# Identity products in TensorE's waits, and bias products with 128 rows, in an eight-core kernel of four attention and four feed-forward layers

### Which function is being tuned?

```python
x = _layernorm(x + _L0_attn_ref(x, ...))   # softmax attention
x = _layernorm(x + _L0_ffn_ref(x, ...))    # product keys: top 8 of 32 x 32 experts, 8 heads
x = _layernorm(x + _L1_attn_ref(x, ...))   # chunked linear ("lightning") attention, 16 heads
x = _layernorm(x + _L1_ffn_ref(x, ...))    # gelu experts, top 3 of 15
x = _layernorm(x + _L2_attn_ref(x, ...))   # attention with forget gates, 16 heads
x = _layernorm(x + _L2_ffn_ref(x, ...))    # silu experts, top 2 of 8
x = _layernorm(x + _L3_attn_ref(x, ...))   # linear attention of normalized q and k
x = _layernorm(x + _L3_ffn_ref(x, ...))    # one mixture of 8 task weights for each batch

# in _L3_attn_ref, where the biases of the change are:
qkv = (x @ qkv_w + qkv_b).reshape(b, n, 3, H, D)
q = _l2norm(q); k = _l2norm(k)
kv = jnp.einsum('bhnd,bhne->bhde', k, v)
out = jnp.einsum('bhnd,bhde->bhne', q, kv)
```

### What does the change do?

`keep_clock` multiplies the bf16 identity with itself, repeated to 512 columns, `count` times, into a bank that isn't in use at that time. It is called at seven places: twice ahead of the heads of the product keys and after the third head of each of their tiles but the last, once for each group in the lightning layer, ahead of both pairs of the linear layer's second group, between its transposes back and forth, and in the last layer ahead of the product that waits for the mean. That makes 60 such products in all. The bias products of the linear layer multiply a 128-row matrix that is one in its first row and zero elsewhere with the biases, which were already on all 128 partitions; GpSimd sets that matrix a layer earlier. In the lightning layer a semaphore for the cleared state is dropped, and VectorE waits for GpSimd's first sum, which comes after the clearing on that engine.

```diff
--- before.py
+++ after.py
@@ -158,6 +158,11 @@
 
         return self.linear.yT if self.apart(n) else self.yT
 
+    def keep_clock(self, pe, bank, count):
+
+        for _ in range(count):
+            pe.matmul(self.bank[bank], self.identb, bc(self.identb, 1, 4), start=True, stop=True)
+
     def norm_pe_back(self, pe, n):
 
         pe.wait_ge(self["y_ready"], n + 1)
@@ -441,7 +446,7 @@
 
     EARLY = ALL_NT - GT
     TURN = 4
-    GATE = 0
+    GATE, BLOCK = 0, 2
     OUT, Y, BACK, STATS, APPLY, FORTH = 8 * GT + 4, 8 * GT + 14, 8 * GT + 15, 8 * GT + 16, 8 * GT + 17, 8 * GT + 18
 
     DVE_STEPS = ((0,), (1,), (), (2,), (), (3,), (4, 5))
@@ -557,6 +562,9 @@
         pe.wait_ge(net["p_cast"], 1)
         self.sim_pe(pe, 0)
         self.sim_pe(pe, 1)
+        pe.wait_ge(net["tables_made"], 2)
+        pe.wait_ge(net["p_gelu"], 4)
+        net.keep_clock(pe, 0, 4)
         for i in range(self.FIRST, self.DOWNS):
             self.down_pe(pe, i)
             if self.sim_after(i):
@@ -565,6 +573,7 @@
         pe.wait_ge(net["p_gelu"], self.DOWNS)
         self.rank_pe(pe, 0)
         self.rank_pe(pe, 1)
+        net.keep_clock(pe, 2, 4)
         for t in range(NT):
             for h in range(PH):
                 i = t * PH + h
@@ -582,6 +591,8 @@
                     net.norm_pe_back(pe, LN[1])
                 if i == self.FORTH:
                     net.norm_pe_forth(pe, LN[1])
+                if h == self.BLOCK and t + 1 < NT:
+                    net.keep_clock(pe, 2, 4)
         self.out_pe(pe, NG - 1, 0, 8)
 
     def centre_pe(self, pe, start, stop):
@@ -1116,6 +1127,8 @@
                           .then_inc(net["l_scores"], 1)
                     if pr == 0 and t % 8 != 7:
                         self.added(pe, t)
+                    if pr and k == 0:
+                        net.keep_clock(pe, 3, 4)
                     if pr:
                         self.output(pe, t, 0)
                     elif k:
@@ -1250,7 +1263,7 @@
             return
         new = self.state[:, (t + 1) % 2, :, :]
         if t == 0:
-            dve.wait_ge(net["l_cleared"], 1)
+            dve.wait_ge(net["l_summed"], 1)
         dve.wait_ge(net["l_added"], t + 1 - t // 8)
         added = net.bank[2].rearrange("p (c e) -> p c e", c=8)
         for half in range(2):
@@ -1267,7 +1280,7 @@
         net = self.net
         pool.wait_ge(net["w2_loaded"], 16 * 12)
         net.layer_start(pool, 2)
-        pool.memset(self.state, 0.0).then_inc(net["l_cleared"], 1)
+        pool.memset(self.state, 0.0)
         for g in range(NG):
             for p, c in enumerate(self.ORDER):
                 if p == 1:
@@ -2402,6 +2415,9 @@
 
         net = self.net
         net.layer_start(pool, 5)
+        pool.memset(net.linear.first, 0.0).then_inc(net["u_first"], 1)
+        pool.wait_ge(net["u_first"], 1)
+        pool.memset(net.linear.first[0:1, :], 1.0)
         self.gates.pool_sel(pool)
         for g in range(NG):
             for c in range(self.SHARED, C2):
@@ -2448,6 +2464,7 @@
         self.kv = a.take(P)
         self.oT = a.take(2, GW)
         self.yT = a.take(GW)
+        self.first = a.take(P)
 
     def early_pe(self, pe, k):
 
@@ -2472,7 +2489,7 @@
         net = self.net
         pe.wait_ge(net["e2_prod"], C2 * NG)
         for k in range(GT):
-            pe.matmul(net.bank[4 + k][:, 0:3 * P], net.ones[0:1, :], self.b[0:1, :], start=True, stop=False)
+            pe.matmul(net.bank[4 + k][:, 0:3 * P], self.first, self.b, start=True, stop=False)
 
     def project_pe(self, pe):
 
@@ -2502,6 +2519,7 @@
             pe.matmul(bank[g % 2], self.wp, self.oT[:, g % 2, :], start=True, stop=True).then_inc(net["out_ready"], 1)
         for g in range(NG):
             net.norm_pe_back(pe, n + g)
+        net.keep_clock(pe, 6, 6)
         for g in range(NG):
             net.norm_pe_forth(pe, n + g)
 
@@ -2511,6 +2529,8 @@
         for k in range(GT):
             u = g * GT + k
             if k % self.PAIR == 0:
+                if g:
+                    net.keep_clock(pe, 0, 3)
                 pe.wait_ge(net["u_unit"], u // self.PAIR + 1)
             mm = pe.matmul(bank[1][:, 0:P], self.qkv[:, u, P:2 * P], self.qkv[:, u, 2 * P:3 * P],
                            start=(u == 0), stop=(u == NT - 1))
```

### What did one profiled run look like?

One profiled execution on the slowest core, in us unless ns is written; L12 is line 12 of the kernel. 1 busy time (PEld: TensorE's weight loads), 2 busy tenths in 40 slices (PEclk: granted clock), 3 DMA queues, 4 the chain that ended last, 5 costly groups with the idle time before them and its releaser, 6 DMA issues.

```text
span 922.2 us, 11474 instructions; the slowest of 8 cores (914.8 to 922.2 us)
## 1 busy us (share of the span) xinstructions
PE 803.2 (87%) x3936; PEld 411.5 (45%) x3936; DVE 562.9 (61%) x1702; ACT 330.9 (36%) x694; POOL 301.0 (33%) x231
## 2 busy tenths in 40 slices
PE   6889767777979999989999998887899989999966
PEld 3456335655657434344433333343344334434433
DVE  1776579999896563852343355667888433532555
ACT  2344644333330011013343362353455754323222
POOL 0002447777667571761000500301000014434310
PEclk9999889999989999999999999989999999999877
DMA  8100500000000500003000042133012000000200
GB/s 256 51 1 25 176 1 1 1 1 2 1 1 1 196 1 0 1 1 116 3 0 1 4 74 34 22 73 62 1 58 100 2 1 0 0 1 0 92 0 6
DMA packets 16628, 31.55 MB, mean 34 GB/s; under 512 B 4926, under 2 KB 13486, under 8 KB 15150
## 3 DMA queue, kind: packets, MB, share of 16 engines
q1 hardware_dynamic: 15802, 30.72, 11.9%
q0 software_dynamic: 768, 0.10, 0.1%
HBM read 28.91 MB, written 1.70 MB: 33 GB/s over the span
## 4 chain that ended last, share of the span: by engine, by line
PE 60%; DVE 21%; issue 8%; POOL 4%; ACT 4%; DMA 2%; SPq 0%; POOLq 0%; DVEq 0%; ACTq 0%
PE banks L1482 6%; PE banks L1497 5%; DVE work L918 4%; PE banks L2281 4%; DVE late_weights L2122 3%; PE banks L1918 3%; PE banks L2282 3%; PE banks L2325 3%; PE banks L1896 3%; PE banks L634 3%; PE banks L620 3%; PE banks L1877 3%; DVE work L980 2%; PE banks L700 2%; PE banks L1129 2%
## 5 line engine op out<-in xcount | busy, mean ns | idle before, releaser
L1028 POOL TENSOR_TENSOR work<-work 128x1024 f32<-128x1024 f32 x64 | 123.0, 1956 | 57.2 <-DVE work L984 48.8
L2122 DVE TENSOR_REDUCE late_weights<-banks 128x1 f32<-128x512 f32 (+3 forms) x192 | 94.9, 550 | 17.7 <-PE banks L1879 14.4
L1944 ACT ACTIVATE work<-banks 128x1024 f32<-128x1024 f32 (+3 forms) x96 | 73.7, 809 | 60.3 <-PE banks L1898 45.4
L918 DVE SCALAR_TENSOR_TENSOR work<-banks,work 128x1024 f32<-128x1024 f32 x64 | 76.8, 1214 | 20.0 <-PE banks L700 12.1
L1548 ACT ACTIVATE work<-banks,expert_weights 128x512 f32<-128x512 f32 x68 | 46.3, 686 | 91.4 <-PE banks L1482 91.3
L238 POOL TENSOR_TENSOR rstd<-variance_eps,constants 128x4 f32<-128x4 f32 (+1 forms) x17 | 17.0, 998 | 181.5 <-DVE variance_eps L222 181.5
L634 PE MATMUL banks<-constants,work 128*128 128x128 f32 x512 | 72.4, 289 | 3.7 <-DVE expert_weights L932 3.6
L700 PE MATMUL banks<-work 128*128 128x512 bf16 x128 | 41.4, 409 | 39.1 <-DVE work L918 38.3
L1482 PE MATMUL banks<-xT,expert_weights 128*128 128x512 f32 x136 | 74.4, 632 | 0.7 <-ACT work L1548 0.7
L634 PEld LDWEIGHTS banks<-constants,work 128*128 128x128 f32 x512 | 64.3, 150 | 20.0 <-issue 11.1
L2246 POOL DMA_DIRECT2D work<-late_weights x24 | 12.7, 534 | 180.5 <-DVE late_weights L2119 140.0
(11 more groups left out here) (343 smaller groups left out, 1533.3 us busy)
## 6 DMA issues: line engine op xcount, KB each, us to landing
expert_weights<-in_e_w SPq DMA_DIRECT2D x2, 2176.0 KB
late_weights<-in_t_tw SPq DMA_DIRECT2D x1, 2048.0 KB, 8.8
work<-split_q SPq DMA_DIRECT2D x32, 64.0 KB
expert_weights<-in_t_tw SPq DMA_DIRECT2D x1, 2048.0 KB, 9.1
work<-split_k SPq DMA_DIRECT2D x8, 192.0 KB
expert_weights<-in_e_wg SPq DMA_DIRECT2D x1, 1152.0 KB, 7.7
expert_weights<-in_e_wu SPq DMA_DIRECT2D x1, 1152.0 KB, 11.2
expert_weights<-in_e_wd SPq DMA_DIRECT2D x1, 1152.0 KB, 11.8
```

The costliest lines, as they stand in the source:

```text
L918: dve.scalar_tensor_tensor(out=weights, in0=net.pairs[(2, 0)[h % 2]][:, :], scalar=8.0, in1=weights, op0=ALU.is_gt, op1=ALU.mult).then_inc ...
L1028: pool.tensor_tensor(out=e, in0=bc(fx[:, h, :], 2, PKEYS), in1=bc(ed[:, PH + h, :], 1, PKEYS), op=ALU.mult).then_inc(net["p_pairs"], 1)
L1944: act.activation(self.e[:, n % 2, 2 * pair:2 * pair + 2, lo:GW], net.pairs[2 + pair][:, :].rearrange("p (q t) -> p q t", q=2)[:, :, lo:GW] ...
L2122: dve.reduce_max(self.m[:, r, 2 * it + half, h:h + 1], bank[:, 0:width], AX.X).then_inc(net["f_unit_read"], 1)
```

### What were the times without the change?

| what | value |
|---|---|
| time, median of 3 runs | 934.34 us (922.07 to 944.29) |
| profiled execution's own time | 923.98 us |
| its span, slowest core (core 2) | 922.2 us |
| spans of the 8 cores | 914.8 to 922.2 us |
| granted TensorE clock, mean of core 2 | 0.958 of full speed |
| TensorE products (PE) busy | 803.2 us, 87% |
| VectorE (DVE) busy | 562.9 us, 61% |
| ScalarE (ACT) busy | 330.9 us, 36% |
| GpSimd (POOL) busy | 301.0 us, 33% |
| chain that ended last: PE, DVE, issue | 60%, 21%, 8% |
| idle time of PE at L700, waiting for VectorE's L918 | 38.3 us in 21 waits |

### What did the forecast say?

TensorE was taken to lead the chain of waits, alternating with VectorE where the change acts. Gains of 3.5, 2.5, 4.5 and 4.5 us less 1 us gave 14 us (1.5%): likeliest 917 us, range 903 to 931.

### Faster or slower?

The edit hardly moved the run time (-0.42%).

The median of 21 runs went from 923.9 us to 919.23 us. The ratio of the comparison is 0.9958, with a 95% interval of 0.9945 to 0.9971: faster by 0.4%, or 3.9 us. (The ratio leaves out disturbed runs, of which both had some, so it says a little less than the two medians.) These are more runs of the kernel before than the three shown ahead of the prediction, whose median of 934.34 us was high.

The account below looks back on a forecast made before the run.

Parts of the forecast that it names:

- Slow time is there, and half of it comes back where it lies on the path: Product keys and two last layers: 18 and 7 us, 14 and 13 us slow; half of what lies on the path returns.
- The product keys' tiles give 4.5 us: Tiles of the product keys: could give 12 us, but VectorE is busy 112.57 of 125 us, so 4.5 us.
- 1 us in all set aside for pauses that stay too long and products in the way: Whole change: pauses too long for the clock to hold, and added products in the way, cost 1 us.
- The down products give 2.5 us: Linear layer's eight down products: 6.79 us on the chain, about 3.4 at full clock; 2.5 us counted as gain.
- From the biases to the projection's copies, 3.5 us: Linear layer, bias products to projection: projection 5.42 us, about 2.7 at full clock; ScalarE's copies then pace; gain 3.5 us.
- The rest of the last two layers, 4.5 us: Last two layers outside those two stretches: about 17 slow us, giving 4.5 us.
- The products are nearly free: The 60 added products: at most 0.3 us each, most in pauses like that of 3.18 us, so nearly free.

### Why was the prediction right in its direction and wrong in its size?

**The main cause of the outcome.** The change is 0.4% faster because TensorE's clock falls less often in the last two layers: from the first bias product to the end the mean of eight cores went from 53.94 to 49.87 us, and slow time there (time at the lower level of the clock) from 23.4 to 6.2 us. With the products ahead of these layers taken out, the kernel had the same ratio to the kernel before, 0.9954 beside 0.9958, and took 49.77 us from there to the end.

**"Slow time is there, and half of it comes back where it lies on the path."** Right in kind. In the last layers, 17.2 us less of slow time gave 4.07 us, less than half of the 8.6 that it would be if TensorE set the pace throughout. The Trainium skill, "TensorE: Matmul & The Clock Gate" (section "HAM oscillation — how this bites in real kernels", and its list of terms), counts the penalty of a throttled stretch as half of its length; this case has 4.07 of 8.6 us, so that figure is an upper bound where another engine is on the chain.

**"The product keys' tiles give 4.5 us."** This is the step that failed, by the most: the whole stage gave 0.3 us. The size of the prize was about right, for 23 of 48 intervals between two table fillings (six on each of eight cores) had a slow stretch just ahead of the filling, and at 1.6 us each that is 4.6 us for each core. But I took it that the products would keep the clock up, with 1 us in all set aside for pauses that stay too long and products in the way, and they did not. Four products in one pause of a tile left 1.77 us of it and nothing in the other pauses of 1.73 and 0.61 us, and slow time went only from 26.9 to 20.5 us; 15 intervals of 48 were still slow. Of the 1.6 us that this gave, 0.8 were lost behind the last filling to GpSimd's 19.19 us of sums, and 0.5 ahead of the second filling for a reason that stays open. With 9 products in that pause and 5 in the one of 1.73 us, slow time fell to 10.2 us and the kernel's ratio to 0.9925; with those left out that lay where TensorE is busy itself, to 0.9898.

**"The down products give 2.5 us."** They gave 0.2 us (48.56 to 48.35). I read 6.79 us from the chain of core 2, the slowest, which had two slow stretches there; four of the eight cores had one, and took 48.1 us for the stage, the others up to 49.3. On a core with one stretch, ScalarE's gelu is nearly the whole chain there, before and after, so on the mean about 0.5 us was to be won, and not 2.5.

**"From the biases to the projection's copies, 3.5 us."** It was 1.46 us: 0.40 up to the projection and 1.06 behind it. The projection did fall to 2.85 us where the clock held, but on half of the cores it fell again behind the biases and the projection took 4.5 us. In addition, the last pair of tiles waits on VectorE for the pair before it: on the chain of core 7 of the kernel after, its last step for one pair (0.49 us) is followed at once by the first for the next.

```profile
877.53 0.49 DVE work L2622 x2
878.02 0.47 DVE work L2610
```

**"The rest of the last two layers, 4.5 us."** It was 2.6 us, most of it in two places: 1.14 us up to the gate product, behind the six products between the transposes, and 1.24 us from the gate to the second matrix's first mixing product, behind the four ahead of the mean. What became faster there are the three mixing products of the first matrix: 4.1 to 4.5 us on six of eight cores before, where they met the lower clock, and 2.84 on all eight after. Core 0 before and after:

```profile
899.57 4.54 PE L2715 MATMUL banks<-late_weights,work 128*128 128x512 f32 x6 [0.69 <-ACT work L2730]
```

```profile
897.46 2.84 PE L2736 MATMUL banks<-late_weights,work 128*128 128x512 f32 x6 [0.69 <-ACT work L2751]
```

**"The products are nearly free."** Right for the four of the change (1.03 us, wholly inside the pause): the sixth interval between fillings is 22.5 us with and without them. They are not free where TensorE itself is the path; nine and five there made that interval 23.6.

**The biases.** That the projection ran slow, 5.42 us on core 2, was in the trace, and I had not asked what let the clock fall ahead of it. With 60 products and one-row biases, the end of the kernel took 51.43 us in place of 49.87. A product of one row keeps TensorE busy in the trace but did not keep its clock: it fell during such products on 13 of 16 cores, as they began on one, and right behind them on two. Through products of 128 rows, all but one of them zero, it stayed up on 39 of 40. Why the rows matter, these runs don't show. The run that changed nothing but the biases gained 0.75 us there, at a ratio of 0.9982.

**The time.** That the time came near the forecast is luck. 919.23 us is close to the 917 forecast only because the kernel before had a median of 923.9 us in its 21 runs and not 934.34; of the 14 us forecast, 3.9 came. (Taken off 934.34 us they make 920; the forecast lay 3 us below that without a term for it.)

### What carries over to other kernels?

Before one pays for a higher clock, count on every core which slow stretches lie where TensorE is the chain, and what each costs there (here about 1.6 us just ahead of a table filling and nothing elsewhere in the tile); the slowest core's chain alone is one draw of several. Filler products in one pause of a recurring pattern can be too few, and they belong only where another engine is waited for: 4 in one pause of each tile gave nothing that the times show, 9 and 5 in two pauses gave 0.3% more, and leaving out the 19 in the way gave nearly as much again. After each gain, look who is next on the chain, here GpSimd's run of sums.

### What did the runs show of the hardware?

Slow stretches come at other places on other cores of one execution: of the six intervals between the second filling and the last, one core of the kernel before had two with such a stretch at the end, another four. The Trainium skill, "TensorE: Matmul & The Clock Gate" (section "What's actually happening"), says that the monitor behind the clock runs free of the kernel's start, so that the point of a transition depends on where the work lands; the traces agree, with spans from 185.2 to 189.2 us for one stage.

The clock fell behind pauses of 1.73 and 0.61 us with products between them (core 7 of the change, 150 us), and during one-row products with TensorE busy throughout (core 2 of the kernel with 60 products and one-row biases: busy for the whole of 864 to 866 us, and 0.50 in the microsecond behind). It stayed at 1.00 through one pause of over 3 us: on core 2 of the kernel before, TensorE had nothing to do from 177.1 to 180.2 us.

```profile
178.00:180.00 2.00, 0.00 (x0) 0.00 (x0) 2.00 (x2) 0.00 (x0) 0.80 (x1) 1.00 0.00 0
180.00:182.00 2.00, 1.75 (x12) 1.36 (x13) 2.00 (x11) 0.00 (x0) 2.00 (x2) 1.00 0.00 0
```

In the sessions of the experiments the granted clock stood between the two levels in the first attention and in the lightning layer, here on core 0 of the kernel with 9 and 5 products in the tiles, less the 19:

```profile
310.00:312.00 2.00, 2.00 (x5) 0.85 (x5) 2.00 (x6) 0.00 (x0) 1.86 (x2) 0.85 0.98 287
312.00:314.00 2.00, 2.00 (x5) 0.77 (x5) 1.38 (x3) 0.00 (x0) 0.94 (x1) 0.81 1.01 287
```

On core 0 of the kernel before it was 1.00 at the same place, and the stage took 2 to 3 us less. Neither the stage from the first turned weights to L659 nor the last two layers had it on any core. The Trainium skill, "TensorE: Matmul & The Clock Gate" (section "Seeing it yourself"), describes a peak-current limiter that takes a die to 13/16 of the clock once three of its cores run dense products; 0.81 is that figure, and it was there in all five experiments and in neither of the first two profiles. Why one session has it and another doesn't was not tried.
